# The sine scaling of the values moved from VectorE to ScalarE in a cosine-attention and mixture-of-experts kernel

**Profile.** The page is one execution under the profiler, slowest core; times in us unless marked ns, Lnnn a source line. Parts: engine busy times, 40 slices in busy tenths (PEclk is TensorE's granted clock), DMA queues, the critical chain, the costliest instruction groups (busy, mean ns, idle before and its releaser), DMA issues.

```text
span 361.7 us, 11471 instructions
## 1 busy us (share of the span) xinstructions
PE 338.2 (94%) x4381; PEld 307.0 (85%) x4381; DVE 232.5 (64%) x742; ACT 157.2 (43%) x369; POOL 130.1 (36%) x130
## 2 busy tenths in 40 slices
PE   7999999999999999999999999999999999999910
PEld 7788999888899988889998878998889899999910
DVE  4778985478766547886654789756656555555416
ACT  4664442455244245534414553432345555655600
POOL 4000833210186321017732010645137676555430
PEclk9999999999999999999999999999999999999985
DMA  7953332430001000000100006100556677676128
GB/s 257 324 216 138 143 140 91 181 130 11 17 19 50 17 2 2 1 11 26 52 12 8 0 3 204 48 28 26 159 155 195 190 207 235 209 196 190 35 81 268
DMA packets 32773, 38.67 MB, mean 107 GB/s; under 512 B 4139, under 2 KB 25024, under 8 KB 31696
## 3 DMA queue, kind: packets, MB, share of 16 engines
q1 hardware_dynamic: 27248, 31.90, 28.0%
q0 software_dynamic: 2272, 4.46, 3.7%
q10 hardware_dynamic: 3200, 1.58, 1.5%
HBM read 22.91 MB, written 15.47 MB: 106 GB/s over the span
## 4 chain that ended last, share of the span: by engine, by line
PE 82%; DVE 9%; DMA 3%; issue 2%; POOL 1%; ACT 1%; ACTq 0%; DVEq 0%; POOLq 0%
PE ps L1176 9%; PE ps L1374 9%; PE ps L1128 9%; PE ps L1359 9%; PE ps L1218 8%; PE ps L1155 8%; PE ps L1183 7%; PE ps L1060 6%; PE ps L1062 6%; PE ps L1061 6%; DMA zin<-zbuf 2%; PE ps L1208 2%; PE ps L1137 2%; PE ps L1346 1%; DVE am L755 1%
## 5 line engine op out<-in xcount | busy, mean ns | idle before, releaser
L651 ACT ACTIVATE hT<-ps,b1t 128x128 f32<-128x128 f32 x156 | 44.5, 368 | 35.1 <-PE ps L1359 35.1
L441 POOL TENSOR_TENSOR on<-tcs,rden 128x1024 f32<-128x1024 f32 x16 | 30.4, 1903 | 81.0 <-DVE rden L778 81.0
L483 POOL DMA_INDIRECT ybuf<-yr,slot x32 | 31.8, 994 | 66.2 <-DVE yr L850 31.1
L608 ACT ACTIVATE os<-ps 128x260 f32<-128x260 f32 x64 | 24.8, 388 | 65.4 <-PE ps L1183 65.4
L765 DVE TENSOR_TENSOR state<-ps,state 128x260 f32<-128x260 f32 x64 | 27.4, 428 | 38.0 <-ACT os L608 35.9
L524 POOL DMA_INDIRECT zbuf<-z,tokens x39 | 38.4, 984 | 27.5 <-DVE z L1003 23.0
L1374 PE MATMUL ps<-w_sb,hT 128*128 x312 | 41.8, 277 | 0.6 <-DVE zs L999 0.4
L1176 PE MATMUL ps<-vcs,am 128*64 128x65 f32 x1024 | 42.2, 225 | 0.0
L1359 PE MATMUL ps<-xb,w1b 128*128 128x128 f32 x312 | 41.8, 277 | 0.1
L1176 PEld LDWEIGHTS ps<-vcs,am 128*64 128x64 f32 x1024 | 36.8, 137 | 3.9 <-issue 0.2
L755 DVE TENSOR_TENSOR am<-ps,pair 128x1024 f32<-128x1024 f32 x32 | 38.6, 1207 | 1.8 <-PE ps L1128 1.8
(11 more groups left out here) (120 smaller groups left out, 560.6 us busy)
## 6 DMA issues: line engine op xcount, KB each, us to landing
w1b<-in_L_ffn_w SPq DMA_DIRECT2D x39, 256.0 KB, 2.8
ybuf<-blank SPq DMA_DIRECT2D x8, 1152.0 KB, 4.9
yb<-ybuf SPq DMA_DIRECT2D x39, 72.0 KB, 2.4
w_sb<-in_L_ffn_w SPq DMA_DIRECT2D x8, 256.0 KB, 4.2
x_sb<-in_L_attn_x SPq DMA_DIRECT2D x4, 256.0 KB, 5.4
pair<-c_pair SPq DMA_DIRECT2D x16, 64.0 KB, 2.0
zin<-zbuf SPq DMA_DIRECT2D x4, 256.0 KB, 4.9
zin<-zbuf ACTq DMA_DIRECT2D x4, 256.0 KB, 5.6
```

The lines of the kernel that those rows point to most:

```text
L441: pool.tensor_tensor(on[:, c % 2, :, :], tcs[:, c % 2, :, 0:DH], rden[:, c % 2, :, None].broadcast_to([P, H, DH]), ALU.mult).then_inc(on_o ...
L483: pool.indirect_dma_start(ybuf, bass.IndirectOffsetOnAxis(ap=slot[:, k, c:c + 1], axis=0), yr[:, k, c, :], None).then_inc(y_out[u], 16)
L651: act.activation(hT[:, b % 2, f, :], ps[:, b % 2 * 2 + f // 2, f % 2 * P:f % 2 * P + P], ACT.Gelu, bias=b1t[:, b % XR, f:f + 1]).then_inc( ...
```

**Old kernel.**

| what | value |
|---|---|
| time, median of 3 | 363.3 us (363.23 to 363.57) |
| the profiled execution's own time | 363.52 us |
| its span in the profile | 361.7 us |
| TensorE (PE) busy | 338.2 us, 94% |
| VectorE (DVE) busy | 232.5 us, 64% |
| ScalarE (ACT) busy | 157.2 us, 43% |
| GpSimd (POOL) busy | 130.1 us, 36% |
| share of the chain that ended last | PE 82%, DVE 9%, DMA 3%, issue 2% |

**Task.**

```python
x = layernorm(x)
Q, K, V = x @ Wq + bq, x @ Wk + bk, x @ Wv + bv       # 16 heads of 64
Qp, Kp = relu(Q), relu(K)
# position t has the weights cos(t), sin(t)
S_cos += (Kp * cos)[:, None] * V[None, :]             # running over the tokens
S_sin += (Kp * sin)[:, None] * V[None, :]
num = (Qp * cos) @ S_cos + (Qp * sin) @ S_sin
den = sum(Qp * cos * z_cos + Qp * sin * z_sin)        # z: the running sums of Kp * cos, Kp * sin
x = x0 + (num / max(den, 1e-6)) @ Wo + bo
```

**Modification.** ScalarE takes the scaling by the sine, with an activation that copies from `vb` into the sine's half of `vcs` and scales by the position's sine. VectorE keeps the addition and the scaling by the cosine. ScalarE does the scaling of values product m right after it has drained projection 2m + 3, the projection that TensorE works behind values product m; the last one comes after the keys of the first 128 tokens. A semaphore of its own (`v_sin`) counts them, and whoever waited for the scalings (VectorE before it writes that half of the buffer again, ScalarE's first `out_sums`, TensorE's first product with `vcs`) now waits for both.

```diff
+SINE_AT = {_j + 1: _m for _j, _m in V_AT.items()}
...
+            def values_sine(i, m):
+
+                act.wait_ge(v_add, i * V_JOBS + m + 1)
+                act.activation(vcs[:, m // 2, (m % 2) * 8:(m % 2) * 8 + 8, 1, 0:DH],
+                               vb[:, m % 2, :].rearrange("p (h d) -> p h d", d=DH), ACT.Copy,
+                               scale=rot[:, 1, i * SC + m // 2:i * SC + m // 2 + 1]).then_inc(v_sin, 1)
+
             def front(i, tail):
                 for j in range(QK_JOBS):
                     ...
                     act.activation(dst, ps[:, j % 4, :], ACT.Relu, bias=bcols[:, col:col + 1]).then_inc(big_ok, 1)
+                    if j in SINE_AT:
+                        values_sine(i, SINE_AT[j])
                     if tail and j == OT_AT:
                         turn_out(i - 1, SC - 1)
                     if tail and j == YT_AT:
                         y_turned(i - 1, 6)
                 keys(i, 0)
+                values_sine(i, V_JOBS - 1)
...
                 if n == 0:
                     act.wait_ge(v_rot, i * V_JOBS + V_JOBS)
+                    act.wait_ge(v_sin, i * V_JOBS + V_JOBS)
...
                 if m >= 2:
                     dve.wait_ge(v_rot, i * V_JOBS + m - 1)
+                    dve.wait_ge(v_sin, i * V_JOBS + m - 1)
                 dve.tensor_tensor(vb[:, m % 2, :], ps[:, 4, :], bv_all[:, (m % 2) * 512:(m % 2) * 512 + 512],
                                   ALU.add).then_inc(v_add, 1)
                 dve.wait_ge(v_add, i * V_JOBS + m + 1)
-                for s in range(2):
-                    last = dve.tensor_scalar(vcs[:, m // 2, (m % 2) * 8:(m % 2) * 8 + 8, s, 0:DH],
-                                             vb[:, m % 2, :].rearrange("p (h d) -> p h d", d=DH),
-                                             rot[:, s, i * SC + m // 2:i * SC + m // 2 + 1], None, ALU.mult)
-                last.then_inc(v_rot, 1)
+                dve.tensor_scalar(vcs[:, m // 2, (m % 2) * 8:(m % 2) * 8 + 8, 0, 0:DH],
+                                  vb[:, m % 2, :].rearrange("p (h d) -> p h d", d=DH),
+                                  rot[:, 0, i * SC + m // 2:i * SC + m // 2 + 1], None, ALU.mult).then_inc(v_rot, 1)
...
                 if g == 0:
                     pe.wait_ge(v_rot, i * V_JOBS + 2 * c + 2)
+                    pe.wait_ge(v_sin, i * V_JOBS + 2 * c + 2)
```

More of the change, by code:

```diff
@@ L258, in moe_block @@
         v_rot = sem("v_rot")
+        v_sin = sem("v_sin")
         kn_ps = sem("kn_ps")
```

**Outcome.** Run time stayed within half a per cent, down by 0.27%.

The changed kernel takes 362.59 us (median of 10 runs, 362.14 to 362.82), the kernel before 363.43 us on the same occasions. The medians differ by 0.84 us; the ratio on record for the runs is 0.9973, 95% interval 0.9964 to 0.9982, which is 0.98 us less, with 0.65 to 1.31. The forecast was 362.0 us, a gain of 1.3 us, with a range of 361.5 to 363.1.

A forecast was written before the change was run, and what follows sets the result against it. The prediction took TensorE, busy 94% of the span, to bound the kernel; 1.1 us at three later stages' masks and 0.19 us in the first stage summed to 1.3 us off, giving 362.0 us, range 361.5 to 363.1.

The forecast's parts named there:

- the sum of 1.3 us: Whole kernel: 1.1 us at the masks of three later stages plus 0.19 us in the first stage.
- VectorE's chain to the mask at the end of each later stage: End of the three later projection stages: VectorE finishes last, TensorE waits 0.37 us; the change takes one 0.44 us scaling off.
- the whole wait of 0.36 us for the mask would go in each of the three stages: Second scores, three later stages: mask ends near 90.33 us, before the ranks at 90.55, so TensorE's wait goes, 1.1 us.
- elsewhere the removed scalings lie in idle time: Rest of the projection stages: taking the other scalings off VectorE was to gain nothing, as they lie in idle time.
- the first stage gains 0.19 us at the third values product: First stage: VectorE frees the bank 0.44 us earlier, so the product starts at 15.44 instead of 15.63 us, 0.19 us off.
- a scaling costs ScalarE 0.60 to 0.69 us and just fits: Projection stages: ScalarE idles 0.71 us per 2.09 us period, room for one scaling of 0.60 to 0.69 us.
- The narrow place that the forecast named: Outputs' transposed copy after the fourth projection: ScalarE estimated to end it 0.3 us before TensorE projects it.
- the strongest counter-case: Four stages: scaling over 0.9 us, ScalarE lags, TensorE waits about 1 us in each, 367 us; chance of slower 0.09.
- the expert stage hands the gain through: Later expert stage: should pass the gain to the kernel's end, though its transfers may absorb some; no size given.

**Why the prediction was right on the whole, and wrong in two steps.**

The change made the kernel faster because TensorE, which sets the time, waited for VectorE at seven places in the projection stages, and each wait had at least one scaling of 0.4 us in the chain ahead of it. Taking just those scalings off VectorE (one in the first stage, two in each later one, 7 of the 32 moved) put TensorE 1.97 us ahead of the kernel before at the end of the last projection stage, and the kernel took 362.02 us, 0.49% less than before (0.25 to 0.72%). With all 32 moved TensorE was 1.30 us ahead, and the time fell by 0.98 us (0.65 to 1.31), 0.27%: VectorE's mask, on which TensorE's second scores wait, started late in two stages for a reason that has to do with its place in VectorE's instruction stream. The direction and the range held. That the sum of 1.3 us met the lead of 1.30 us is luck: two mistakes in it, 0.6 us too much at the masks and 0.5 us left out at the normalisation, nearly cancelled.

*That TensorE bounds these stages and VectorE's chain to the mask at the end of each later stage is what counts:* right, and this is the largest term. The mask is VectorE's product of the first scores with a table for pairs of positions; TensorE writes the second scores into the same banks, and so waits for it. With only the seventh scaling of the three later stages moved, TensorE gained 0.40, 0.40 and 0.39 us and the kernel took 362.29 us, 0.45% less than before (0.31 to 0.59%). The forecast took 0.44 us off the chain for a scaling, half of a pair's 0.88 us; the pair became one of 0.49 us, so it was 0.39 us, still enough to end the wait.

*That the whole wait of 0.36 us for the mask would go in each of the three stages, 1.1 us:* this step failed in the changed kernel. TensorE gained 0.05, 0.06 and 0.39 us there, 0.50 us. In two of the three stages VectorE paused for a quarter of a microsecond between the last step of the choice of experts and the mask, with nothing to wait for that the profile names; the mask started 0.35 us late, and nearly all of the gain was lost. The pause belongs to places in VectorE's instruction stream, 128 instructions apart. By taking 32 instructions out of that stream the change put the masks of these two stages on such places (its instructions 192 and 320); the last stage's mask was number 449 and went through. Pushing VectorE's stream by 22 small memsets at its start freed both masks and put the first stage's mask on number 64, which then lost 0.42 us; pushing by 21 freed all four, and the kernel took 361.91 us, 0.55% less than before (0.36 to 0.73%), against 0.27% unpushed. That is about what the change is worth when no mask stands on such a place.

What happens at such a place was not shown. The profile has 17 packets with 0.14 MB on an instruction queue (q14), about 8 KB each. In each of the eight kernels' traces one of them begins within 2.2 us of VectorE's instructions 64, 192, 320 and 448, and they move with the stream: the first in the run begins at 37.73 us in the changed kernel, at 28.50 us with 22 memsets and at 28.06 us with 21. So they go with the place, and that code is loaded there is likely. But where the mask was late the packet began only after the mask had started (at 90.19 us for a mask at 89.27, 153.98 for 153.31, 28.50 for 27.84): the mask did not wait for that packet to arrive, and what held it stays open. Nor does every such place show a pause. In the kernel before one of them fell into the row of `max` instructions of the choice of experts, and these ran on at their usual distance; in the last stage of the changed kernel one fell on the wait just ahead of the mask, and the mask was not late. The Trainium skill (Runtime: NRT & Kernel Launch, section Instruction fetch mechanics) tells of code that is loaded in blocks of 16 KiB, 256 instructions, and of a crossing that is mostly hidden. If the pause is such a crossing, the distance of 128 instructions and the 0.35 us that TensorE lost at each of the two masks differ from both, and the measurement decides.

*That elsewhere the removed scalings lie in idle time:* this failed too, to the good. In the middle of each later stage VectorE normalises rows that TensorE then transposes, and TensorE's weight load for them stood 0.37 us in wait in the kernel before. With only the third and fourth scaling of the later stages moved this wait went, TensorE was 0.16 us earlier in each stage, and the kernel took 363.25 us, 0.18% less (0.03 to 0.34%). The wait could be read in the list of waits before (us in total, times, longest):

```profile
PEld ps L1224 <- DVE yr L812: 1.1, 3, 0.4
```

The chain that ended last, to which the forecast kept, does not name it: of the 0.37 us TensorE lost only 0.16, since it was busy with earlier matmuls for the rest.

*That the first stage gains 0.19 us at the third values product:* right in its mechanism and short in size. It gained 0.29 us, and one scaling, the first, gave it all. The start moved by the 0.19 us of the forecast; 0.11 us more came from the matmul behind it. In the kernel before, the matmul that had waited started at 15.63 us and the next 0.33 us later:

```profile
15.96 0.40 PE L1061 MATMUL ps<-W,xT_hi 128*128 128x512 f32 x1
```

In the changed kernel, where the first of the two does not wait, they start 0.22 us apart. So this wait cost TensorE its own length and 0.11 us more. The masks gave 0.40 us in place of the 0.36 of the wait; whether that is of the same kind was not followed.

*That a scaling costs ScalarE 0.60 to 0.69 us and just fits:* it took 0.72 us, a little above the range, and still left about 0.2 us idle in a period of two projections and a values product, since ScalarE's instructions overlap in the records (one of 0.72 us began 0.59 us behind the start of a drain of 0.69 us). The Trainium skill (ScalarE: Activation LUTs, section What ACT_TABLE_LOAD costs) has 186 ns plus 0.833 ns for each element, and about 93 ns more for each scale or bias read per partition; by that I estimate 706 ns for this scaling with its scale from a tile, and 719 ns were measured, within 2% of it. The narrow place that the forecast named, the transposed output after the fourth projection, held: ScalarE's copies began at 72.11 us and took 1.07 us, and TensorE's projection of them began at 73.63 us without a wait, 0.45 us behind their end where the forecast had 0.3:

```profile
72.11 1.07 ACT L567 ACTIVATE oT<-ps 128x512 f32<-128x512 f32 x2
...
73.63 1.95 PE L1231 MATMUL ps<-wo_sb,oT 128*128 128x128 f32 x16
```

So the strongest counter-case, a ScalarE that lags in every stage, did not come near.

*That the expert stage hands the gain through, with some of it perhaps lost to its transfers:* this holds in the main for the changed kernel, whose lead went from 1.30 to 1.13 us there. It is not a constant: with the seven scalings alone the lead fell from 1.97 to 1.27 us in the profiled execution, and with only the seventh scaling of the three later stages moved it rose from 1.27 to 1.38. The cause was not followed, so differences of a few tenths of a microsecond between the times of these kernels are not explained.

**What to carry to other kernels.**

When an engine off the critical path gets lighter, list every wait of the bounding engine for it (the waits' list, not only the chain that ended last) and ask which instructions lie in the chain ahead of each: here 7 of 32 moved instructions were in such a chain and 25 were not. Lay two traces of the same TensorE order over each other matmul by matmul; gains of 0.05 us stand out there, where the times alone leave 0.3 us open. And when a change removes or adds instructions on an engine, an idle stretch put down to "issue" ahead of a critical instruction may be an accident of its place in the stream: push the stream by a few idle instructions before you blame the change.

**What the runs showed of the hardware.**

VectorE stood idle for 0.27 and 0.25 us ahead of a mask that was its instruction 192 and 320, and a mask that was its instruction 64 started 0.41 us late. Masks at 42, 63, 213, 341, 449 and 470 showed no such pause. I had not expected a place in the stream to cost about as much (0.35 to 0.42 us of TensorE's time) as one scaling of 128x512 saves (0.4 us).
